# Strassen-style three-pass matrix product with a low-rank update: first-group products with the high and low part of x side by side

**Profile.** One profiled execution on the slowest core, in us unless ns is written; L12 is line 12 of the kernel. 1 busy time (PEld: TensorE's weight loads), 2 busy tenths in 40 slices (PEclk: granted clock), 3 DMA queues, 4 the chain that ended last, 5 costly groups with the idle time before them and its releaser, 6 DMA issues.

```text
span 1413.9 us, 29339 instructions
## 1 busy us (share of the span) xinstructions
PE 1392.0 (98%) x11203; PEld 1371.4 (97%) x11203; DVE 1311.5 (93%) x1628; ACT 828.1 (59%) x1135; POOL 51.8 (4%) x64
## 2 busy tenths in 40 slices
PE   8999999999999999999999999999999999999997
PEld 7999999999999999999999999999999999999997
DVE  7999999989999899998999988999999999999975
ACT  6346655566555665556655576555765566655563
POOL 0000000000000000000000000000000000000000
PEclk9999999999999999999999999999999999999998
DMA  7777879988798987998869988799878998788943
GB/s 270 266 253 237 288 247 277 273 259 293 233 296 264 300 269 213 300 271 288 276 216 298 267 293 266 237 279 272 292 258 245 279 278 287 244 265 261 261 150 120
DMA packets 111819, 368.92 MB, mean 261 GB/s; under 512 B 12096, under 2 KB 25408, under 8 KB 111680
## 3 DMA queue, kind: packets, MB, share of 16 engines
q1 hardware_dynamic: 103040, 335.59, 69.7%
q0 software_dynamic: 8064, 29.36, 12.3%
q10 hardware_dynamic: 576, 2.10, 0.4%
HBM read 304.09 MB, written 62.91 MB: 260 GB/s over the span
## 4 chain that ended last, share of the span: by engine, by line
PE 76%; issue 12%; DVE 5%; DMA 4%; ACT 1%; POOL 0%; POOLq 0%; SPq 0%; ACTq 0%; DVEq 0%
PE tb L1025 47%; PE tb L1032 24%; PE bx L972 3%; DMA outT<-y 2%; DVE w_lo L700 2%; PE ta L985 2%; DVE w_raw L697 1%; DMA kept<-xT 1%; DVE form_lo L700 1%; ACT w_hi L439 1%; DVE x_first L697 0%; ACT form_hi L439 0%; POOL outT L680 0%; DVE kept L700 0%; DVE kept L697 0%
## 5 line engine op out<-in xcount | busy, mean ns | idle before, releaser
L1025 PE MATMUL tb<-form_hi,w_hi 128*128 128x256 f32 x3584 | 879.5, 283 | 6.6 <-ACT tb L439 4.2
L1025 PE MATMUL tb<-form_lo,w_hi 128*128 128x256 f32 x3584 | 878.8, 283 | 0.0
L439 ACT ACTIVATE w_hi<-w_raw 128x1024 fp32r<-128x1024 f32 x448 | 473.9, 1058 | 472.4 <-PE tb L1025 413.1
L1025 PEld LDWEIGHTS tb<-form_hi,w_hi 128*128 128x128 f32 x3584 | 686.5, 192 | 13.2 <-ACT tb L439 5.5
L1025 PEld LDWEIGHTS tb<-form_lo,w_hi 128*128 128x128 f32 x3584 | 686.9, 192 | 5.2
L700 DVE TENSOR_TENSOR w_lo<-w_raw,w_hi 128x1024 fp32r<-128x1024 f32 x448 | 543.6, 1220 | 40.7 <-ACT w_hi L439 39.1
L1032 PE MATMUL tb<-form_hi,w_lo 128*128 128x256 f32 x3584 | 504.4, 283 | 4.7 <-DVE w_lo L700 4.6
L1032 PEld LDWEIGHTS tb<-form_hi,w_lo 128*128 128x128 f32 x3584 | 462.4, 192 | 6.6 <-DVE w_lo L700 6.5
L697 DVE TENSOR_TENSOR w_raw<-w_raw 128x1024 f32<-128x1024 f32 x256 | 312.0, 1219 | 0.0
L700 DVE TENSOR_TENSOR form_lo<-kept,form_hi 128x1024 fp32r<-128x1024 f32 (+2 forms) x82 | 91.3, 1115 | 6.6 <-ACT form_hi L439 6.4
L680 POOL DMA_DIRECT2D outT<-y x56 | 48.6, 868 | 1278.2 <-ACT y L439 1278.2
(11 more groups left out here) (55 smaller groups left out, 542.5 us busy)
## 6 DMA issues: line engine op xcount, KB each, us to landing
w_raw<-wT SPq DMA_DIRECT2D x448, 512.0 KB, 5.1
kept<-xT SPq DMA_DIRECT2D x64, 512.0 KB, 6.2
outT<-y SPq DMA_DIRECT2D x56, 512.0 KB, 6.7
outT<-y POOLq DMA_DIRECT2D x56, 512.0 KB, 8.0
x_first<-xT SPq DMA_DIRECT2D x46, 512.0 KB, 6.2
a_raw<-aT SPq DMA_DIRECT2D x56, 128.0 KB, 5.7
outT<-kept SPq DMA_DIRECT2D x16, 256.0 KB, 2.6
x_first<-xT ACTq DMA_DIRECT2D x2, 512.0 KB, 4.2
```

Of the source, the lines that this page charges most:

```text
L439: return nc.scalar.activation(out, in_, COPY)
L1025: last = nc.tensor.matmul(out, w_hi[u % 2][:, k * P:(k + 1) * P], x[:, k * HALF_TOK:(k + 1) * HALF_TOK], start=k == 0 and n == 0 and kind ...
```

**Old kernel.**

| what | value |
|---|---|
| time, median of 3 (lowest to highest) | 1417.65 us (1416.7 to 1418.24) |
| the profiled execution: own time, span | 1415.66 us, 1413.9 us |
| PE busy | 1392.0 us, 98% |
| DVE busy | 1311.5 us, 93% |
| ACT busy | 828.1 us, 59% |
| DMA | 368.92 MB, mean 261 GB/s |
| granted PE clock | 0.996 of full speed |

**Reference program.**

```python
# x (8, 512, 2048) f32; W (8, 2048, 2048); A (8, 2048, 16); B (8, 16, 2048); ids (8,) in 3..7
w = W[ids]
x = x + einsum('bsi,boi->bso', x, w)                          # the large product
Bx = einsum('bni,bri->bnr', x, B[ids])
x = x + einsum('bnr,bor->bno', Bx, A[ids]) * 1.0              # rank 16
```

**Change tried.** The parts of each x factor are stored side by side for each k-tile (`form[f]`: 256 columns high, 256 columns low). Products of the first group (P1, P6, P5, P4) multiply high w by both with one matmul of 512 columns into a whole bank (left half: high, right half: low); low w by high x is added to the left half as before. So such a unit has 8 matmuls of 512 and 8 of 256 columns in place of 24 of 256. ACT copies the right half out, and DVE adds the left half to it. The sums between products of the first group are now kept in PSUM: ACT copies P1, negated, into the bank in which P6 accumulates, and then the result of P6 into the bank of P5, while P4 goes on in P6's bank. The order becomes P6(j), P1(j+1), P5(j), P4(j); the first P1 of a row is computed near the end of the row before, and one P2 of each row is put into the first group. The sum for P5's weights is formed seven steps ahead instead of three. Weight loads are planned into seven buffers by the step at which they are needed, and some sums of x have the other sign. The first loads of the kernel are put in another order.

```diff
 def product(...):
-    bank_free(b, u)
-    pe.wait_ge(w_hi_ready, b * UNITS + u + 1)
+    bank_free(g)
+    pe.wait_ge(w_hi_ready, g + 1)
     for k in range(KT):
...
-        for n, x in enumerate((form_hi[f], form_lo[f])):
-            last = nc.tensor.matmul(out, w_hi[u % 2][:, k * P:(k + 1) * P],
-                                    x[:, k * HALF_TOK:(k + 1) * HALF_TOK],
-                                    start=k == 0 and n == 0 and kind not in ("P2", "P3"), stop=False,
+        if kind in PAIRED:
+            last = nc.tensor.matmul(pair_bank(g), weights, form[f][:, k * TOKENS:(k + 1) * TOKENS],
+                                    start=begins, stop=False, skip_group_check=True)
+        else:
+            for n in range(2):
+                last = nc.tensor.matmul(bank(g), weights, form[f][:, at(2 * k + n)],
+                                        start=begins and n == 0, stop=False, skip_group_check=True)
...
 # ScalarE
-def copy_p1(b, u):
-    act.wait_ge(unit_done, b * UNITS + u + 3)
-    copy(q11[:, at(j)], tb[u % 4][:, 0:HALF_TOK]).then_inc(p1_copied, 1)
+def copy_p1(g):
+    act.wait_ge(unit_done, g + 3)
...
+        bank_released(place(b, j, "P6"))
+        to = pair_bank(place(b, j, "P6"))
+    nc.scalar.activation(to, pair_bank(g), COPY, scale=-1.0).then_inc(p1_copied, 1)
+def copy_right(g):
+    act.wait_ge(unit_done, g + 3)
+    copy(home(g), right_bank(g)).then_inc(right_copied, 1)
+def copy_nu(g):
+    act.wait_ge(unit_done, g + 3)
+    bank_released(place(b, j, "P5"))
+    copy(pair_bank(place(b, j, "P5")), pair_bank(g)).then_inc(nu_copied, 1)
...
 # VectorE
 def evict(...):
-    if kind == "P6":
-        dve.wait_ge(p1_copied, b * OT + j + 1)
-        sub(nu[:, :], bank(u), q11[:, at(j)]).then_inc(evicted, 1)
-    if kind == "P4":
-        add(q21[:, at(j)], bank(u), nu[:, :]).then_inc(evicted, 1)
...
+    else:
+        dve.wait_ge(right_copied, RIGHT_NO[g])
+        add(home(g), bank(g), home(g)).then_inc(evicted, 1)
-def evict_p5(b, u):
-    dve.wait_ge(evicted, b * EVICTS + 3 * j + 1)
-    sub(q12[:, at(j)], nu[:, :], bank(u)).then_inc(evicted, 1)
...
 # order of the units of a row, steps of the weight sums, loads
+    for j in firsts:
+        units += row(j, "P6") + row(j + 1, "P1") + row(j, "P5", "P4")
+    units += row(OT - 1, "P6") + row(gap, "P2") + row(OT - 1, "P5", "P4")
...
+    return units + row(OT - 1, "P7", "P2") + [(b + 1, 0, "P1")] + row(OT - 1, "P3")
...
+        ADD_STEP.setdefault(g, g - (7 if kind == "P5" else 3))
...
+def plan_loads():
+    order = sorted(range(N), key=lambda g: (needed(g), KIND_ORDER.index(kind_of(g)) if kind_of(g) != "P2" else 9, g))
+    slots, before, issue, held = {}, {}, {}, [None] * WSLOTS
+    for n, g in enumerate(order):
+        slot = n if n < WSLOTS else min(range(WSLOTS), key=lambda i: (free_step(held[i]), i))
+        slots[g], before[g] = slot, held[slot]
+        issue[g] = -9 if held[slot] is None else max(free_step(held[slot]) + 1, issue[order[n - 1]])
+        held[slot] = g
```

More of the change, by code:

```diff
@@ L33 @@
 TAIL_SCALAR = (2, 5)
[L35 to L41, removed]
 WARM = 19
-TA_AFTER = {6: 0, 10: 1, 14: 2, 18: 3, 22: 4, 26: 5, 29: 6, 32: 7}
+TA_AFTER = {6: 0, 10: 1, 13: 2, 17: 3, 21: 4, 25: 5, 28: 6, 31: 7}
@@ L45 @@
 TA_COPY = {u + 1: j for u, j in TA_AFTER.items()}
-A_HI = {2: 0, 7: 1, 11: 2, 15: 3, 19: 4, 23: 5, 27: 6, 30: 7}
+A_HI = {2: 0, 7: 1, 11: 2, 14: 3, 18: 4, 22: 5, 26: 6, 29: 7}
 A_LO = {u + 1: j for u, j in A_HI.items()}
 A_LOAD = {u - 3: j for u, j in A_HI.items() if j > 0}
[L49 to L71, removed]
@@ L74, in place @@
-def place(b, j, kind):
[L76 to L85, removed]
@@ L115 @@
[L115 to L133, removed]
+Y_STORE = [{38: 0, 40: 1, 42: 2, 45: 3, 48: 4, 51: 5, 54: 6}, {35 + 3 * j: j for j in range(OT - 1)}]
@@ new lines @@
+Y_HI = [{37: 0, 40: 1, 43: 2, 46: 3, 48: 4, 51: 5, 54: 6}, {36 + 3 * j: j for j in range(OT - 1)}]
+Y_LO = [{u + 1: j for u, j in table.items()} for table in Y_HI]
+BX_AFTER = [{39: 0, 42: 1, 45: 2, 47: 3, 50: 4, 53: 5, 56: 6}, {38 + 3 * j: j for j in range(OT - 2)}]
+LAST_Y_HI = {34 + 2 * j: j for j in range(OT)}
+LAST_Y_LO = {35 + 2 * j: j for j in range(OT)}
+LAST_BX = {35 + 2 * j: j for j in range(OT)}
+LAST_C11 = {35: 0, 50: 1, 51: 2, 52: 3, 53: 4, 54: 5}
+LAST_C11_BX = {37: 0, 51: 1, 52: 2, 53: 3, 54: 4}
@@ new lines, with units_of, own, row @@
+LAST_TA = {51: (0, 1), 52: (2, 3), 53: (4, 5), 54: (6, 7)}
+LAST_ADD = {52: (0, 1), 53: (2, 3), 54: (4, 5)}
+def units_of(b):
+    def own(*names):
+        return [(b, int(name[2]), name[:2]) for name in names]
+    def row(j, *kinds):
+        return [(b, j, kind) for kind in kinds]
+    if b == 0:
+        units = own("P10", "P11", "P20", "P12", "P21", "P13", "P60", "P61", "P50", "P40", "P51", "P41", "P62", "P63",
+                    "P52", "P42", "P14", "P53", "P43")
+        firsts, gap, alone = range(4, OT - 1), 2, 3
+    else:
+        units = []
+        firsts, gap, alone = range(OT - 1), 0, 1
+    for j in firsts:
+        units += row(j, "P6") + row(j + 1, "P1") + row(j, "P5", "P4")
+    units += row(OT - 1, "P6") + row(gap, "P2") + row(OT - 1, "P5", "P4")
+    if b == LAST:
+        for j in range(OT):
+            units += row(j, "P7", "P3")
+        return units + [(b, j, "P2") for j in range(1, OT)]
+    for j in range(alone):
+        units += row(j, "P7", "P3")
+    for j in range(alone, OT - 1):
+        units += row(j, "P2", "P7", "P3")
+    return units + row(OT - 1, "P7", "P2") + [(b + 1, 0, "P1")] + row(OT - 1, "P3")
@@ new lines, with kind_of, bank_numbers @@
+ROWS = [units_of(b) for b in range(BATCH)]
+UNIT = [which for units in ROWS for which in units]
+START = [sum(len(units) for units in ROWS[:b]) for b in range(BATCH)]
+PLACE = {which: g for g, which in enumerate(UNIT)}
+N = len(UNIT)
+def place(b, j, kind):
+    return PLACE[b, j, kind]
+def kind_of(g):
+    return UNIT[g][2] if 0 <= g < N else None
+GAP = {place(0, 2, "P2"): 0, **{place(b, 0, "P2"): b for b in range(1, LAST)}}
+EARLY = range(4)
+def bank_numbers():
+    banks, seeded = [], 0
+    for g, (b, j, kind) in enumerate(UNIT):
+        if kind in ("P1", "P7"):
+            banks.append({1: 1, 3: 3}.get(g, 0))
+        elif kind == "P5":
+            banks.append(1)
+        elif kind in ("P6", "P4"):
+            banks.append(2 + j % 2)
+        elif g in (2, 4):
+            banks.append({2: 2, 4: 1}[g])
+        else:
+            if kind_of(g - 1) == "P6":
+                seeded = 0
+            banks.append(1 if seeded == 15 and b < LAST else (2, 1, 3)[seeded % 3])
+            seeded += 1
+    return banks
@@ new lines, with before_in_bank @@
+BANK = bank_numbers()
+def before_in_bank(g):
+    return max([n for n in range(g) if BANK[n] == BANK[g]], default=None)
+HOME_OF = {"P1": 0, "P4": 1, "P5": 2}
+EVICTED, SEED_NO, RIGHT_NO, P1_NO, NU_NO = {}, {}, {}, {}, {}
+for g, (b, j, kind) in enumerate(UNIT):
+    EVICTED[g] = (EVICTED[g - 1] if g else 0) + {"P1": 1, "P5": 1, "P4": 1, "P7": 2}.get(kind, 0)
+    for numbers, kinds in ((SEED_NO, SEEDED), (RIGHT_NO, tuple(HOME_OF)), (P1_NO, ("P1",)), (NU_NO, ("P6",))):
+        if kind in kinds:
+            numbers[g] = len(numbers) + 1
@@ new lines, with needed, free_step @@
+W_FORM = {}
+for step in range(-4, N):
+    for g in at_step(EYE_STEP, step):
+        W_FORM["eye", g] = len(W_FORM) + 1
+    for g in at_step(ADD_STEP, step):
+        W_FORM["add", g] = len(W_FORM) + 1
+def needed(g):
+    kind = kind_of(g)
+    if kind in ("P5", "P4", "P7"):
+        return ADD_STEP[g]
+    return EYE_STEP[g] if kind in EYE_KINDS else g - 2
+def free_step(g):
+    return max(g - 1, ADD_STEP[USED_BY[g]] if g in USED_BY else -1)
+def plan_loads():
[6 more added lines that the diff above has]
+        held[slot] = g
+    return order, slots, before, issue
@@ L136 @@
+ORDER, SLOT, HELD_BEFORE, ISSUE = plan_loads()
+LOADS_OF = {g: [SLOT[n] for n in ORDER[:i + 1]].count(SLOT[g]) for i, g in enumerate(ORDER)}
 X_OPS = {"s3": 1, "lo2": 2, "lo7": 3, "a22_a12": 4, "s4": 5, "lo3": 6,
@@ L177, in sem @@
             return ctx.enter_context(nc.semaphore(name))
[L179 to L180 removed]
+        form = [sb(f"form{i}", KT * TOKENS, f32r) for i in range(7)]
         x_first = [sb(f"x_first{i}", PIECE, f32) for i in range(2)]
@@ L244, in at, with w_landed, raw_of, bank @@
             return slice(j * HALF_TOK, (j + 1) * HALF_TOK)
-        def w_landed(b, u):
-            return 16 * LOADS_OF[b * UNITS + u]
+        def w_landed(g):
+            return 16 * LOADS_OF[g]
+        def raw_of(g):
+            return w_raw[SLOT[g]]
+        def bank(g):
+            return tb[BANK[g]][:, 0:HALF_TOK]
+        def pair_bank(g):
+            return tb[BANK[g]][:, :]
+        def right_bank(g):
+            return tb[BANK[g]][:, HALF_TOK:TOKENS]
+        def home(g):
+            b, j, kind = UNIT[g]
+            return (q11, q21, q12)[HOME_OF[kind]][:, at(j)]
+        def early_pair(j):
+            region = q11 if j < 2 else q12
```

(202 more changed lines are left out.)

415 lines of the change are left out of this document (180 added, 235 removed).

**After the run.** Run time went up by 1.7%.

The changed kernel takes 1440.9 us (median of 5 runs, 1439.6 to 1442.91), against 1417.2 us for the kernel before, measured beside it: a ratio of 1.0174, 95% interval 1.0162 to 1.0185. It is 24 us slower, where 9 us faster was predicted. The profiled execution took 1441.21 us, with a span of 1439.3 us (before: 1415.66 and 1413.9).

The account below looks back on a forecast made before the run. The prediction took PE to set the time in a steady row, with DVE nearly full in the first groups. Gains and losses summed as 14.3 - 1.8 - 3.5 = 9 us, giving about 1408.5 us, range 1397 to 1424.

Parts of the forecast that it names:

- A wide matmul saves only its fixed part: First-group units: one 512-column matmul replaces two of 256, saving 7 ns for each of 8 pairs in 256 units, 14.3 us.
- DVE's reserve of 1.9 us: Later rows: low parts end 1.9 us before PE asks; faster PE takes 1.8 us of this, 3.5 us lost over seven rows.
- For the new order of first loads I count nothing: Kernel start: the changed order of the first loads was given no gain or loss in the sum.
- The first row gains nothing, since DVE is full: First row, at 120 to 145 us: DVE wholly full while PE idles 1.1 us, so 1.8 us comes off the gain.
- The strongest way to the other side: DVE's 192 evictions wait 0.1 us each for ACT's right-half copy: 19 us lost, ending near 1424 us; slower overall had chance 0.27.

**Why the prediction was wrong.**

The forecast was 1408.5 us, 9 us faster; the kernel takes 1440.9 us, 24 us slower and outside the range of 1397 to 1424 us. The main cause of the measured outcome is that seven weight buffers no longer suffice: the new order and the earlier sums hold tiles longer, so loads of the first group are issued two or three units before they are needed (none or one for most tiles of units 6 to 13) where it was three to five. With one more buffer and the same order of work (the room came from letting the low part of an output tile overwrite its high part) the kernel took 1418.1 us, which takes back 22.8 of the 23.7 us, some 16 of them in the steady rows and 5 in the start. Under that stand two losses that the buffer doesn't heal: most of the start (11.6 of 16.4 us stay), and a last row timed one unit too early (8 us). They are outweighed there by the 15.9 us that the steady rows then gain on the kernel before.

- *A wide matmul saves only its fixed part, 7 ns on each of 8 pairs in 256 units, 14.3 us.* The mechanism holds, and the term was too small: a first-group unit went from 2.88 to 2.79 us, which is 0.09 us for the 0.056 forecast, or 23 us in all. With eight buffers, six and a half steady rows gained 15.9 us of the 20 or so that this makes there.
- *In the later rows DVE's reserve of 1.9 us takes the faster PE, and 3.5 us are lost to it.* This is the step that failed in the rows. DVE's own work wasn't what broke it: with half of each weight tile loaded, and the same work for DVE, the time was 1425.1 us and the rows gained 15.2 us. DVE stood still for tiles that hadn't landed, 17.0 us in 12 waits, where the kernel before had none in those rows; being in order, it passed the delay to PE, which waited 15.5 us for low parts. The prediction took the reserve as given and didn't follow where the changed load plan leaves it. Nor was it PE's speed: with narrow matmuls in the new order DVE still waited 14.8 us, and the time was 1445.4 us.
- *For the new order of first loads I count nothing.* This is the other step that failed: a term put at nothing, and with the order of the first units it is the largest loss at one place, as unit 57 starts 16.4 us late. The first P6 needs two sums that DVE makes right before ACT's split, so the engines work one after the other. With all twelve sums of the first four tiles cut to 8 columns unit 16 started 8 to 11 us earlier and the time was 1432.7 us, but that run also took the sums' work off DVE. With eight buffers, making the first four of them one unit earlier brought unit 8 forward by 5.2 us, of which 0.5 were left at unit 16. Late tiles account for some 5 us, the gain of the start with eight buffers; how the rest divides stays open.
- *The first row gains nothing, since DVE is full.* This missed too: the row loses 16 us, and not because DVE is full, as it was busy for 19.4 of 25 us from 20 to 45 us, against 24.9 before.
- *The strongest way to the other side was that DVE waits for ACT's copies of the right half, for a time near 1424 us.* The direction came, the mechanism didn't: the 192 additions show 0.2 us of idle time before them, in this row of the changed kernel (busy us, mean ns, idle us before):

```profile
L840 DVE TENSOR_TENSOR kept<-tb,kept 128x256 f32<-128x256 f32 x192 | 80.4, 419 | 0.2
```

- *The last row wasn't in the sum at all.* It cost 8 us in the trace: PE asked for the low part of an output tile one unit too early, and waited 6.6 us for five tiles. With three constants put back by one the kernel took 1434.1 us, 6.8 us less.

Three losses were taken away one at a time, the start only in part. Eight buffers together with the mended last row were not run.

The Trainium skill ("Trainium Kernel Development and Optimization", Best Practices) advises to double-buffer so that DMA overlaps with compute. Seven buffers are far more than two, and this case shows that the count says little: what decides is how many units lie between issue and need, here two at 2.8 us each, which the median load of 5.1 us meets and the late ones of 6.6 to 10.5 us don't.

**What to carry to other kernels.**

When a change reorders work or forms an operand earlier, count for each load the steps between the release of its buffer and its first use, before and after, and compare that lead with the time to landing, of the slow loads and not of the median; a full in-order engine turns a late tile into a wait of everything behind it. Go through the start and the end of the program apart from the steady state: a new order can undo there the work ahead that one engine does for the next. And where step tables are shifted, check each against the position of what it depends on.

**What the runs showed of the hardware.**

The granted clock of TensorE fell in the start. The changed kernel, from 34.0 to 36.1 us, right after PE had stood idle for 4.85 us (length, busy us of PE, PEld, DVE, ACT, POOL; clock, DMA):

```profile
34.00:36.10 2.10, 1.81 (x4) 1.49 (x5) 1.59 (x2) 2.10 (x3) 0.00 (x0) 0.50 0.01 6
```

The clock is 0.50, the level of 1.2 GHz, and the 8 wide matmuls took 3.78 us where they take 2.00 at the full clock. A wait of PE thus costs more than its length. The Trainium skill ("TensorE: Matmul & The Clock Gate", Part 1) says that the clock falls to 1.2 GHz when the array has been idle; this trace agrees with 0.50.

DMA engines that are busy 96% of a stretch need not hold up the others: with eight buffers, from 420 to 445 us, PE was busy for all of 25 us and DVE for 24.87. With one unit more of lead the same loads came in time.
